# Starting the scaled pairs of a fused gather, matmul and residual kernel at pair 4 instead of pair 8

### What is the reference?

```python
# x: (128, 64, 1024) f32, itok_B_0_15: (128,) int32, 16 tables L0_cond_weights: (16, 64, 64) f32
W = weights[condition]                            # one 64x64 table for each batch
c = jnp.einsum('bct,bcd->bdt', x, W)
w = w_q.astype(jnp.float16) * scale[None, :]      # w_q: (1024, 1024) int8
out = jnp.einsum('bsi,io->bso', c, w) + bias
return x + out
```

### What does the change do?

`F16`, the first scaled pair, goes from 8 to 4. The 4 added sums of |x| (pairs 4 to 7) and those of pairs 8 and 9 get places of their own in ScalarE's list, two more spreading matmuls stand in TensorE's list (in pair 2 and at the end of pair 3), `find_factors` stands once more in VectorE's, and `scale_x` three times in GpSimd's opening. The load of x of pair 2 is issued ahead of the table's. The table numbers of a pick are read before its first copy.

```diff
@@ -75,7 +75,7 @@
-    F16 = 2 * 4
+    F16 = 4
     ONE = 2.0 ** -25
     SUM_RANGE = (2.0 ** -100, 2.0 ** 102)
     EXPONENT = 0x7F000000
@@ -224,9 +224,9 @@
                 for s in range(SLOTS):
                     period(r * SLOTS + s, s, r)
 
-            for r in range(F16 // SLOTS):
+            for r in range(TWO):
                 one(r)
-            with eng.Fori(F16 // SLOTS, ROUNDS - 2) as r:
+            with eng.Fori(TWO, ROUNDS - 2) as r:
                 one(r)
             one(ROUNDS - 2)
             one(ROUNDS - 1)
@@ -276,10 +276,10 @@
                 load_wq(2, g)
             for g in GROUPS:
                 load_half(1, g, BACK, s_xq[1])
+            load_quarters(2, 2)
             for b in range(BP):
                 sp.dma_start(table[rows(b), :, :], cond_w).then_inc(s_table, DMA)
             sp.dma_start(cond_sb[:, :], cond.rearrange("(a b) -> a b", a=1)).then_inc(s_cond, DMA)
-            load_quarters(2, 2)
             load_quarters(3, 3)
             sp.dma_start(bias_bc[:, :], bias.rearrange("(a o) -> a o", a=1).to_broadcast([P, O])
                          ).then_inc(s_bias, DMA)
@@ -387,14 +387,19 @@
             take_low(2, THIRD)
             nc.gpsimd.memset(ones[:, :], ONE).then_inc(s_ones, 1)
             pool.wait_ge(s_bias, DMA)
+            pool.wait_ge(s_factor, TWO)
+            scale_x(0)
             pool.wait_ge(s_g, HALVES * 2)
             take_low(3, 1)
+            scale_x(1)
             bias_on_sum(0, 0)
             x_on_sum(0, 0)
             pool.wait_ge(s_g, HALVES * 3)
-            take_low(4, 0)
+            take_low16(4, 0)
             bias_on_sum(1, 1)
             x_on_sum(1, 1)
+            pool.wait_ge(s_factor, TWO * 2)
+            scale_x(2)
 
             def period(pair, s, r):
                 if isinstance(pair, int) and pair < SLOTS:
@@ -458,10 +463,8 @@
                     nc.scalar.activation(size[:, :], xq[s][:, :, :].rearrange("p q t -> p (q t)"), ACT.Abs,
                                          accum_out=sums[:, s:s + 1]).then_inc(s_size, 1)
 
-            def pick(pair, two):
-
-                for b in range(BP):
-                    c = act.value_load(cond_sb[0:1, bass.ds(pair * BP + b, 1)], min_val=0, max_val=S - 1)
+            def pick(pair, two, numbers):
+                for b, c in enumerate(numbers):
                     nc.scalar.activation(cw[two][b][:, :],
                                          parts[:, bass.ds(c, 1), b * D:(b + 2) * D].bitcast(fp32)
                                          .rearrange("p a d -> p (a d)"), ACT.Copy).then_inc(s_cw, 1)
@@ -527,15 +530,18 @@
             act.wait_ge(s_thi, 2)
             act.wait_ge(s_tlo, 1)
             act.wait_ge(s_cond, DMA)
-            pick(0, 0)
+            pick(0, 0, table_numbers(0))
+            sum_size(4, 0, 1)
+            sum_size(5, 1, 1)
             act.wait_ge(s_g, HALVES * 2)
             take_high(3, 1)
             for h in range(HALVES):
                 g_high(1, 1, h)
-            pick(1, 1)
+            pick(1, 1, table_numbers(1))
             take_down(0)
             g_high(2, 0, 0)
-            pick(2, 0)
+            pick(2, 0, table_numbers(2))
+            sum_size(6, 2, 1)
             g_high(2, 0, 1)
             take_down(1)
 
@@ -576,12 +582,13 @@
                     return
                 if isinstance(pair, int) and pair < 3:
                     return
-                if scaled(pair):
-                    numbers = table_numbers(pair)
+                numbers = table_numbers(pair)
                 if exists(pair - 1) and not (isinstance(pair, int) and pair == 3):
                     g_high(pair - 1, (s - 1) % TWO, 1)
                 act.wait_ge(s_g, HALVES * pair)
                 take_high(pair + 1, (s + 1) % TWO)
+                if isinstance(pair, int) and pair == 3:
+                    sum_size(7, 3, 1)
                 act.wait_ge(s_o, BP * (pair - 1))
                 if scaled(pair):
                     take_down(pair - 2)
@@ -589,10 +596,12 @@
                     g_high(pair, s % TWO, 0)
                 else:
                     g_high(pair, s % TWO, 0)
-                    pick(pair, s % TWO)
+                    pick(pair, s % TWO, numbers)
                     if not scaled(pair + 1):
                         take_down(pair - 1)
-                if scaled(pair + 5):
+                if isinstance(pair, int) and pair == 4:
+                    sum_size(pair + 4, s, r + 1)
+                if scaled(pair + 5) and not (isinstance(pair, int) and pair < 4):
                     sum_size(pair + 5, (s + 1) % SLOTS, r + 1 + (s + 1) // SLOTS)
 
             rounds(act, period, 1)
@@ -685,10 +694,11 @@
 
             for h in range(HALVES):
                 g_low(0, 0, h)
+            find_factors(0, 1, g_ps[0][1])
+            for h in range(HALVES):
+                g_low(1, 1, h)
             dve.wait_ge(s_xtlo, 3)
             transpose(4, 0, 1, 0)
-            for h in range(HALVES):
-                g_low(1, 1, h)
             add_up(0, 0, 0)
             for h in range(HALVES):
                 g_low(2, 0, h)
@@ -882,7 +892,11 @@
                     pe.wait_ge(s_glo, BP)
                     stage2(0, 0, range(S3_LATE), THIRD)
                     stage3(0, 0)
+
+                    pe.wait_ge(s_ones, 1)
+                    spread_sizes(4, 0, g_ps[0][1])
                     stage2(0, 0, range(S3_LATE, KT), THIRD)
+                    pe.wait_ge(s_clamped, 1)
                     stage2(0, 1, x_two=THIRD)
                     return
                 if isinstance(pair, int) and pair == 3:
@@ -894,6 +908,8 @@
                     stage2(1, 1, range(S3_LATE))
                     stage3(2, 0)
                     stage2(1, 1, range(S3_LATE, KT))
+
+                    spread_sizes(6, 2, g_ps[0][1])
                     return
                 if scaled(pair):
                     two = s % TWO
@@ -918,8 +934,6 @@
                     return
                 stage2(s % TWO, 0)
                 if s % TWO and scaled(pair + 3):
-                    if pair + 3 == F16:
-                        pe.wait_ge(s_ones, 1)
                     split_done(pair - 1)
                     spread_sizes(pair + 3, (s + 3) % SLOTS, g_ps[(s + 1) % TWO][1])
                 stage3(pair - 1, (s - 1) % TWO)
```

### Where does the old version spend its time?

How to read it: one execution, slowest core, us unless ns; L and a number is a source line. 1 busy time by engine, 2 the same in 40 slices (tenths; PEclk the granted TensorE clock), 3 DMA queues, 4 the chain that set the end, 5 groups by cost and what they waited for, 6 DMA issues and landing times.

```text
span 537.0 us, 9583 instructions
## 1 busy us (share of the span) xinstructions
PE 530.3 (99%) x2354; PEld 350.9 (65%) x2354; DVE 446.0 (83%) x551; ACT 451.8 (84%) x703; POOL 413.6 (77%) x261
## 2 busy tenths in 40 slices
PE   8999999999999999999999999999999999999996
PEld 4787866666666666666666666666666666666663
DVE  7888788888888988888888888888888888888865
ACT  6788889898898898888988988988988988987864
POOL 3546878788787887787887787887787887889983
PEclk9999999999999999999999999999999999999999
DMA  6959687777977777877778877779777779985744
GB/s 185 245 105 222 175 201 199 193 182 200 221 170 200 187 182 212 195 190 201 179 186 221 189 186 209 171 188 229 173 189 196 181 200 223 226 222 117 214 106 186
DMA packets 58464, 102.75 MB, mean 191 GB/s; under 512 B 6577, under 2 KB 41650, under 8 KB 58450
## 3 DMA queue, kind: packets, MB, share of 16 engines
q1 hardware_dynamic: 48914, 70.60, 41.7%
q0 software_dynamic: 8640, 31.46, 35.3%
q10 hardware_dynamic: 896, 0.52, 0.3%
HBM read 69.01 MB, written 33.55 MB: 191 GB/s over the span
## 4 chain that ended last, share of the span: by engine, by line
PE 97%; ACTq 1%; ACT 1%; DVE 0%; issue 0%; POOL 0%; DVEq 0%; POOLq 0%
PE g_ps L770 39%; PE g_ps L777 36%; PE o_ps L848 11%; PE g_ps L757 10%; PE g_ps L874 0%; ACTq L500 0%; ACTq L494 0%; PE g_ps L799 0%; DVE gg L632 0%; ACT L505 0%; ACT w L477 0%; POOL xt_lo L375 0%; DVEq L119 0%; ACT gg L472 0%; ACT xt_hi L482 0%
## 5 line engine op out<-in xcount | busy, mean ns | idle before, releaser
L770 PE MATMUL g_ps<-w,xt_hi 128*128 128x512 f32 x896 | 237.0, 407 | 0.0
L632 DVE TENSOR_TENSOR gg<-g_ps,gg 64x512 fp32r<-64x512 f32 x252 | 173.6, 689 | 49.1 <-ACT gg L472 43.0
L777 PE MATMUL g_ps<-w,lo 128*128 128x512 f16 x896 | 204.0, 380 | 0.0
L472 ACT ACTIVATE gg<-g_ps 64x512 fp32r<-64x512 f32 x252 | 148.2, 588 | 61.7 <-PE g_ps L770 52.3
L770 PEld LDWEIGHTS g_ps<-w,xt_hi 128*128 128x128 f32 x896 | 168.6, 188 | 42.5
L349 POOL TENSOR_TENSOR res<-res,bias_bc 128x1024 f32<-128x1024 f32 x60 | 129.6, 2160 | 68.1 <-DVE res L660 68.1
L660 DVE TENSOR_TENSOR res<-o_ps,low 64x1024 f32<-64x1024 f32 x120 | 146.7, 1223 | 8.1 <-ACT low L489 4.6
L777 PEld LDWEIGHTS g_ps<-w,lo 128*128 128x128 f16 x896 | 81.1, 98 | 105.0 <-issue 15.8
L340 POOL TENSOR_TENSOR lo<-xt,xt_hi 128x1024 f16<-128x1024 f32 x56 | 141.1, 2520 | 2.5 <-ACT xt_hi L439 2.5
L489 ACT ACTIVATE low<-o_ps 64x1024 f32<-64x1024 f32 x124 | 125.1, 1009 | 2.7 <-PE o_ps L848 1.1
L626 DVE STREAM_TRANSPOSE xt<-xq 128x1024 f32<-128x1024 f32 x62 | 77.2, 1245 | 21.3 <-POOL xq L356 18.9
(11 more groups left out here) (64 smaller groups left out, 169.8 us busy)
## 6 DMA issues: line engine op xcount, KB each, us to landing
xq<-in_x_dram SPq DMA_DIRECT2D x248, 128.0 KB, 4.0
out_dram<-res SPq DMA_DIRECT2D x62, 512.0 KB, 3.2
res<-in_x_dram POOLq DMA_DIRECT2D x60, 512.0 KB, 5.5
wq_words<-in_x_dram SPq DMA_DIRECT2D x2, 512.0 KB, 7.0
res<-in_x_dram SPq DMA_DIRECT2D x2, 512.0 KB, 4.3
xq<-in_x_dram SPq DMA_DIRECT2D x12, 64.0 KB, 2.3
out_dram<-wq_words SPq DMA_DIRECT2D x3, 256.0 KB, 2.0
wq_words<-in_L_ffn_w_q_dram SPq DMA_DIRECT2D x4, 128.0 KB, 2.6
```

The lines of the kernel that those rows point to most:

```text
L472: nc.scalar.activation(gg[two][b][rows(b), cols(h)], g_ps[two][h][rows(b), :], ACT.Copy).then_inc(s_ghi, 1)
L632: nc.vector.tensor_tensor(gg[two][b][rows(1 - b), cols(h)], g_ps[two][h][rows(b), :], gg[two][b][rows(b), cols(h)].bitcast(fp32), ALU.subtract
L770: last = nc.tensor.matmul(g_ps[two][h][:, :], xt_hi[two][:, k, :], w[:, k, cols(h)], start=(first and k == 0), stop=(not first and k == KT ...
L777: last = nc.tensor.matmul(g_ps[two][h][:, :], lo16[two][:, k, :], w16[:, k, cols(h)], start=(first and k == 0), stop=(not first and k == K ...
```

### What were the times without the change?

| | before |
|---|---|
| median of 3 runs | 538.73 us |
| the profiled execution's own time, span | 538.72 us, 537.0 us |
| PE (TensorE matmul) busy | 530.3 us, 99% |
| ACT (ScalarE) busy | 451.8 us, 84% |
| DVE (VectorE) busy | 446.0 us, 83% |
| POOL (GpSimd) busy | 413.6 us, 77% |
| chain that ended last, share on PE | 97% |
| one sum of absolute values (line 458, ACT), mean of 56 | 1058 ns |
| matmul of L757 (plain), L770 (high), L777 (16-bit), mean | 396, 407, 380 ns |

### What was expected?

TensorE, busy 99% of the span, was taken to bound the kernel. Stalls of 2.0 us and under 0.2 us of small matmuls against a 1.3 us gain were taken as 0.5 us or so more: 539.2 us, range 537.5 to 540.5.

### Faster or slower?

New time over old: 1.0027, so close to no change.

The changed kernel takes 540.14 us (median, 540.09 to 540.42), against 538.74 us for the kernel before in the same rounds: 1.4 us slower, ratio 1.0027, 95% interval 1.0017 to 1.0037. Its profiled execution has a span of 538.4 us, against 537.0.

A forecast was written before the change was run, and what follows sets the result against it.

The forecast's parts named there:

- The gain of four pairs at a faster pace: Four newly scaled pairs at 0.32 us less each give 1.3 us; two more small matmuls cost under 0.2 us.
- A wait of 0.4 us at the small matmul that spreads the sums: Opening, behind stage 3 of pair 0: TensorE stalls about 0.4 us for two ScalarE sums ending near 26.5 us.
- That the earlier load of pair 2 costs TensorE nothing: Opening: it only swaps two transfers of one size; nothing on TensorE waits for GpSimd's later table copies.
- The waits for VectorE's additions ahead of stage 3 of pairs 1 and 2: Opening: ScalarE's three sums delay its copy down, then VectorE's addition; 0.3 us at pair 1, 0.9 us at pair 2.
- The wait in pair 4: Scaling of pair 6 behind two GpSimd additions delays VectorE's turn and addition for stage 3 of pair 3: about 0.4 us.
- The sum: Whole kernel: 2.0 us of stalls and under 0.2 us of small matmuls against 1.3 us gain; about 0.5 us slower.
- That ScalarE catches up later: Pairs after the opening: ScalarE has about 1 us of room in each and catches up.

### Why was the prediction right in direction, and 0.9 us short?

The main cause of the outcome: the four pairs that are now scaled do run faster, by 1.13 us together, but preparing them puts more work and a longer chain into the opening, where ScalarE and VectorE have no room, and TensorE falls 2.5 us behind, nearly all of it waiting. Stage 3 of a pair is its second, short matrix product, and it can start only when VectorE has read the pair before out of `o_ps`. Counted by starts of matmuls against the kernel before, TensorE is 0.41 us late at stage 3 of pair 0, 1.07 at pair 1, 1.80 at pair 2; stage 3 of pair 3 then costs another 0.74 us. 1.80 + 0.74 - 1.13 = 1.41 us, which is the delay of the last stage 3 as well and the 1.4 us of the medians (540.14 against 538.74). A kernel in which these waits are removed took 537.61 us, 1.06 us less than the kernel before. It sums |x| of pairs 4 to 7 over 32 columns only, loads the table ahead of x of pair 2 again, scales pair 6 on GpSimd ahead of the adding load of pair 1, and turns pair 4 on VectorE without waiting for its scaling. It shows what the faster pairs are worth without the waits and is no kernel to use, since its output of pair 4 is wrong.

The forecast was 539.2 us, between 537.5 and 540.5, with a loss of about 0.5 us. The time lies in the range, the loss was nearly three times as large. The highest chance, 0.48, was given to a change within 0.2%; the measured ratio, 1.0027, falls under "slower by over 0.2%", given 0.30, though its interval (1.0017 to 1.0037) reaches just below that line. Point by point:

- **The gain of four pairs at a faster pace, 1.3 us less under 0.2 us for small matmuls.** Right: 1.13 us with one small matmul counted in; the other, in pair 2, cost 0.13 us. The 16-bit weight loads take 98 ns in the profile, the 32-bit ones 188 ns. The Trainium skill, page "TensorE: Matmul & The Clock Gate", section "Weight-path perf modes", describes a faster weight load that brings nothing for 32-bit floats; 98 against 188 ns agrees. How much of the pace comes from it, no run here shows.
- **A wait of 0.4 us at the small matmul that spreads the sums.** Wrong in place, and not what its own times give: the sums were to end near 26.5 us and TensorE to arrive at 26.4 to 26.5, which is at most 0.1 us. There was no wait. TensorE came 0.41 us late for another reason and started it at 26.76 us; the sums had ended at 26.51. With only the loads put back in their old order TensorE came earlier, and the wait did show: 0.28 us by the starts.
- **That the earlier load of pair 2 costs TensorE nothing.** This step failed. The table landed over 2 us later (GpSimd's first copy of it starts at 18.05 us, against 15.63 before); VectorE's subtraction on it then ran beside GpSimd's copy of the table and GpSimd's own subtraction, and took 1.96 us instead of 1.18. TensorE waited 0.77 us ahead of pair 2, not 0.35. With the two loads exchanged and nothing else changed, the kernel before took 539.15 us against 538.67; that ratio's interval begins at 1.0, but the trace shows TensorE 0.41 us late to the end. Inside the change it cost nothing in the total: with the old order put back there the kernel took 540.08 us, because later waits swallowed the gain.
- **The waits for VectorE's additions ahead of stage 3 of pairs 1 and 2, 0.3 and 0.9 us.** Right in mechanism and near in size. The copy of pair 1 out of `o_ps` was forecast at 36.7 us and started at 36.50; VectorE's addition was to end near 40.2 and ended at 40.14. The starts give 0.53 us at pair 1 and 0.73 us at pair 2, 1.26 us against 1.2; with the small matmul between them stage 3 of pair 2 is 1.39 us later relative to that of pair 0. The prediction put the second wait down to ScalarE alone. With the sums of pairs 4 to 7 cut to 32 columns the kernel took 538.62 us, 1.52 us less, but a wait of 0.48 us stayed before stage 3 of pair 2. VectorE's own list was equally full: the turn of pair 4 had stood where VectorE now waits 1.80 us for the spread sums, and was moved behind that wait. Taking only that turn out of the chain changed nothing (540.1 us); in the kernel with short sums, the old order of the loads and the earlier scaling of pair 6 it brought 0.76 us (538.37 to 537.61).
- **The wait in pair 4, where the scaling of pair 6 stands behind two additions on GpSimd, 0.4 us.** Right in mechanism, mis-sized: 0.74 us. The last of the two is the issue of an adding load; with the scaling moved ahead of that issue alone the kernel took 539.38 us, 0.76 us less. With short sums alone this wait went as well, so it needs both the lag of the pairs before and GpSimd's order.
- **The sum.** The terms written down were 2.0 us of waits and under 0.2 us of matmuls against 1.3 us, which is up to 0.9 us. The forecast of 0.5 us was shaded below its own terms, for which no row spoke. Unshaded it would have been 539.6 us. The rest up to 540.14, 0.5 us, is the wait ahead of stage 3 of pair 3 (0.74 against 0.4), 0.06 us at pairs 1 and 2, and 0.1 us in gain and small matmuls; the 0.4 us of the load order stands by luck in the place of the 0.4 us forecast for the spread.
- **The table numbers, read before the first copy of a pick.** The prediction has no term for this part of the change, and the rows show none: the two copies of a pick take 0.51 us in pairs 0 to 2 in both kernels. No run separates it.
- **That ScalarE catches up later.** Right: from pair 5 on a pair takes 8.12 to 8.14 us, and no later stage 3 waits.

### What carries over to other kernels?

A cheaper form of the main work in a pipeline needs its preparation to run ahead. Before moving its start forward, write down for the first few tiles when each helper engine reaches the operation that TensorE waits for, with the operations now ahead of it. A saving that is a pace (here 0.28 us a pair) is easily outweighed by a few waits in the filling of the pipeline. When two engines' lists both end at the moment a matmul needs, relieving one shows nothing, or half; an experiment that finds no effect of a cause alone has not cleared it until it has been tried together with the others. And the swap of two loads can be free in bytes and still not in time, by which operations it makes overlap.

### What did the runs show of the hardware that was not expected?

- VectorE's subtraction with two SBUF inputs took 1.18 us alone and 1.96 us beside GpSimd's copy and subtraction; GpSimd's subtraction took 2.41 us and then 3.37. The order of both lists was the same.
- VectorE's `inverse<-clamped`, an operation on two numbers of each partition, took 0.17 us wherever no GpSimd operation ran beside it. Wherever it started beside GpSimd's addition it took 0.58 to 1.87 us and ended 0.01 to 0.03 us after that addition, up to 92 us in all nine traces. Such a small operation was thus held until the other engine's ended. Two rows of the kernel before, the ends at 74.66 and 74.68 us:

```profile
72.51 2.15 POOL L349 TENSOR_TENSOR res<-res,bias_bc 128x1024 f32<-128x1024 f32 x1
72.81 1.87 DVE L616 TENSOR_SCALAR inverse<-clamped 128x2 int32<-128x2 int32 x1
```

  In the changed kernel this made it 0.80 us at 43.56 us and delayed nothing that TensorE waited for.
- With x of pair 2 loaded first, the wait ahead of pair 2 was not the same in all kernels: 0.72, 0.75, 0.77, 0.96 and, once, 0.53 us. It followed the landing of the table: GpSimd's first copy of it started at 18.01, 18.04, 18.05, 18.25 and 17.84 us. What moves the landing was not tried.
